# Split parts copied straight into the score stacks, with rings of three PSUM banks and one bank for the diagonal blocks

## The diff under test

The split parts no longer pass through DRAM: for each of the six terms and each half of the heads, one copy takes a part from SBUF into its 8 rows of a stack. For that the projection columns are ordered by dimension in place of by head, and the far stacks get a second buffer. The A pass and all transposes and projections share a ring of three banks. The B pass has three banks in the decayed stream, with a fourth for the diagonal blocks of four heads, and four in the causal one. ScalarE takes a unit's exponentials after the copies of the next unit, and it issues the store of the result. Splits, projections and turns are moved to other units. Cut to its core:

```diff
-Q_RUNS = [(0, 3, 0), (3, 5, 0), (5, 6, 0)]
-K_RUNS = [(0, 3, 0), (3, 5, 1), (5, 6, 2)]
+Q_PARTS = [0, 0, 0, 1, 1, 2]
+K_PARTS = [0, 1, 2, 0, 1, 0]
...
-SPLIT_AT = {DECAYED: [(1, 6), (1, 9), (2, 2), (2, 6)], CAUSAL: [(1, 12), (2, 7)]}
...
+SPLIT_AT = {DECAYED: [(1, 0), (1, 3), (1, 6), (1, 9)], CAUSAL: [(1, 4), (1, 8)]}
...
+RING = 3
+BRING = {DECAYED: 3, CAUSAL: 4}
+DUP = 3
+STACK_LOADS = 2 * TERMS
...
+def ring_plan(ka, kp, kn):
+    plan, last, slot = {}, [None] * RING, 0
+    for g in range(GROUPS):
+        for u in range(UNITS):
+            if ka and (g, u) == (GROUPS - 1, UNITS - RING):
+                slot += -slot % RING
+            for name in ring_users(ka, kp, kn, g, u) + ([("a", g, u)] if ka else []):
+                plan[name] = slot % RING, last[slot % RING]
+                last[slot % RING] = name
+                slot += 1
+    return plan, last
...
-        far = sb("far", [P, 2, PAIRS, SEQ], BF16)
-        probs = sb("probs", [P, UNITS, SEQ + P])
+        far = [sb(f"far{i}", [P, 2, PAIRS, SEQ], BF16) for i in range(2)]
+        probs = sb("probs", [P, UNITS, SEQ])
+        dups = sb("dups", [P, QT, HEADS_PER_GROUP, P])
...
-        residual = x_in
+        residual = sb("residual", [P, QT, D])
...
+        ring = [pb(f"ring{i}", [P, SEQ]) for i in range(RING)]
+        ring_bf = [r[:, :].bitcast(BF16) for r in ring]
+        score_b = [pb(f"score_b{i}", [P, SEQ]) for i in range(4)]
...
-        score_a = [pb(f"score_a{i}", [P, SEQ]) for i in range(2)]
-        score_b = [pb(f"score_b{i}", [P, 2 * SEQ]) for i in range(2)]
...
+        def b_bank(grp, u):
+            b, g, par, kind = grp
+            n = 64 * b + UNITS * g + u
+            if kind == CAUSAL:
+                if decayed and isinstance(b, int) and b == decayed and g == 0 and u < BRING[CAUSAL]:
+                    return score_b[u % 4], 64 * b
+                return score_b[u % 4], n + 1 - BRING[CAUSAL]
+            near_end = g == 0 and u < 2 and par == 0
+            return score_b[(UNITS * g + u + par) % 3], n - 1 if near_end else n - 2
...
+            def load_stack(p, kind, par, i):
 
                 wait_apart(sp, sp_passed, part2_ready, tensors_before(p, kind) + i + 1)
                 k = STACKS[kind][i]
-                dst = t["scratch"][par, k].rearrange("h d n s -> (h d) n s")
-                for first, end, part in Q_RUNS if k in (Q_UP, Q_DOWN) else K_RUNS:
-                    n = end - first
-                    src = parts[:, i, 0:n, :] if k in (Q_UP, Q_DOWN) else \
-                        parts[:, i, part:part + 1, :].to_broadcast([P, n, SEQ])
-                    sp.dma_start(dst[:, first:end, :], src).then_inc(parts_stored, 16)
-            def load_stack(par, k, p0, p1, signal):
-                src = t["scratch"][par, k].rearrange("(c e) d n s -> e (d n) c s", e=2)
+                loaded = near_loaded if k in (Q_UP, K_DOWN) else far_loaded
                 for odd in range(2):
-                    sp.dma_start(stacked(par, k, odd, TERM_ROWS)[:, p0:p1, :], src[odd, :, p0:p1, :])\
-                      .then_inc(signal, 16)
-            def load_near(p, kind, par):
-                wait_apart(sp, sp_passed, parts_stored, 48 * (tensors_before(p, kind) + len(STACKS[kind])))
-                wait_apart(sp, sp_passed, b_scored, 64 * (p - 1))
-                load_stack(par, Q_UP, 0, PAIRS, near_loaded)
-                load_stack(par, K_DOWN, 0, PAIRS, near_loaded)
-            def load_far(b, g, par):
-                wait_apart(sp, sp_passed, b_scored, 64 * (b - 1) + UNITS * (g + 1))
-                wait_apart(sp, sp_passed, far_loaded, 16 * FAR_LOADS * (GROUPS * b + g))
-                load_stack(par, Q_DOWN, 2 * g, 2 * g + 2, far_loaded)
-                load_stack(par, K_UP, 2 * g, 2 * g + 2, far_loaded)
+                    rows = stacked(par, k, odd, TERM_ROWS)
+                    for n, part in enumerate(Q_PARTS if k in (Q_UP, Q_DOWN) else K_PARTS):
+                        sp.dma_start(rows[HD * n:HD * (n + 1), :, :], parts[HALF * odd:HALF * (odd + 1), i, part, :])\
+                          .then_inc(loaded, 16)
...
+                if kn:
+                    wait_apart(sp, sp_passed, b_scored, 64 * b)
+                    load_stack(p, kn, 1 - par, 0)
+                    load_stack(p, kn, 1 - par, STACKS[kn].index(K_DOWN))
...
+                if kn == DECAYED:
+                    load_stack(p, kn, 1 - par, STACKS[kn].index(Q_DOWN))
+                    load_stack(p, kn, 1 - par, STACKS[kn].index(K_UP))
...
-                h, n = HEADS_PER_GROUP * g + j, 64 * b + UNITS * g + u
-                wait(pe, b_exped, n - 1)
+                h = HEADS_PER_GROUP * g + j
+                ps, exped = b_bank(grp, u)
+                wait(pe, b_exped, exped)
...
-                ps, cut = score_b[u % 2], P * (kt + 1)
-                keys = slice(P * kt, cut)
+                    if kind == DECAYED and g == 0:
+                        pe.wait_ge(far_loaded, 16 * 2 * STACK_LOADS * (b + 1))
+                keys = slice(P * kt, P * (kt + 1))
                 if kind == DECAYED:
 
-                    nc.tensor.matmul(ps[:, SEQ - cut:SEQ], head_rows(par, K_DOWN, h, ROWS)[:, keys],
-                                     head_rows(par, Q_UP, h, ROWS)[:, 0:cut], start=True, stop=True)
-                    nc.tensor.matmul(ps[:, SEQ:2 * SEQ - P * kt], head_rows(par, K_UP, h, ROWS)[:, keys],
-                                     head_rows(par, Q_DOWN, h, ROWS)[:, P * kt:SEQ], start=True, stop=True)\
-                      .then_inc(b_scored, 1)
+                    def own_keys(i):
+                        own = HEADS_PER_GROUP * g + i
+                        return nc.tensor.matmul(score_b[DUP][:, P * i:P * (i + 1)],
+                                                head_rows(par, K_DOWN, own, ROWS)[:, keys],
+                                                head_rows(par, Q_UP, own, ROWS)[:, keys], start=True, stop=True)
+                    if j == 2:
+                        own_keys(0)
+                        own_keys(2).then_inc(dup_even, 1)
+                    if kt > 0:
+                        nc.tensor.matmul(ps[:, 0:P * kt], head_rows(par, K_DOWN, h, ROWS)[:, keys],
+                                         head_rows(par, Q_UP, h, ROWS)[:, 0:P * kt], start=True, stop=True)
+                    last = nc.tensor.matmul(ps[:, P * kt:SEQ], head_rows(par, K_UP, h, ROWS)[:, keys],
+                                            head_rows(par, Q_DOWN, h, ROWS)[:, P * kt:SEQ], start=True, stop=True)
+                    if j == 3:
+                        pe.wait_ge(dup_even, 16 * b + QT * g + kt + 1)
+                        own_keys(1)
+                        last = own_keys(3)
+                    last.then_inc(b_scored, 1)
                 else:
-                    nc.tensor.matmul(ps[:, SEQ:2 * SEQ - P * kt], head_rows(par, K_DOWN, h, ROWS)[:, keys],
+                    nc.tensor.matmul(ps[:, 0:SEQ - P * kt], head_rows(par, K_DOWN, h, ROWS)[:, keys],
...
+                def take(name):
+                    at, user = plan[name]
+                    if user:
+                        wait_released(user, b, kn)
+                    elif kp:
+                        wait(pe, a_maxed, 64 * b + 1 + at - RING)
+                    elif ka and left[at]:
+                        wait_released(left[at], b - 1, first_kind)
+                    return at
...
+            def exponentials(grp, u):
+                b, g, _, kind = grp
+                kt, j = divmod(u, HEADS_PER_GROUP)
+                wide = SEQ if kind == DECAYED else SEQ - P * kt
+                ps, _ = b_bank(grp, u)
+                act.wait_ge(b_scored, 64 * b + UNITS * g + u + 1)
+                if j == 0:
+                    wait(act, pv_done, 16 * b + 4 * g + kt - 3)
+                if j == HEADS_PER_GROUP - 1 and kind == DECAYED:
+                    nc.scalar.activation(dups[:, kt, :, :].rearrange("p j q -> p (j q)"), score_b[DUP][:, :], ACT.Exp)
+                nc.scalar.activation(probs[:, u, 0:wide], ps[:, 0:wide], ACT.Exp).then_inc(b_exped, 1)
+            def store_result(q, kind):
+                act.wait_ge(y_ready, q + 1)
+                dst = t["x1"][q] if kind == DECAYED else t["h"][q - decayed]
+                act.dma_start(dst.rearrange("(t p) d -> p t d", p=P), y[:, :, :]).then_inc(y_stored, 16)
...
+                        if late:
+                            exponentials(*late)
+                        late = (now, u) if now else None
...
+                if kp:
+                    store_result(q, kp)
```

More of the change, by code:

```diff
@@ L104, in scored, with ring_users @@
     return (b, g - 1, par, ka) if ka else None
+def ring_users(ka, kp, kn, g, u):
+    users = []
+    maxed = ka if g else kp
+    if maxed and u == MAX_TURN_AT[maxed]:
+        users.append(("maxt", g))
+    if u == HEADS_TURN_AT and flushed(0, g, 0, ka, kp):
+        users.append(("heads", g))
+    for name, kind, at in (("xt", kn, TURN_AT.get(kn)), ("q", kn, QUERIES_AT.get(kn)),
```

(153 more changed lines are left out.)

280 lines of the change are left out of this document (114 added, 166 removed).

## The computation

```python
# layer 1: attention with a decay on the scores, in a residual with layernorms
q = ln(x) @ Wq; k, v = latent(ln(x)) @ W_up_k, latent(ln(x)) @ W_up_v
scores = clip(q @ k.T * scale) * exp(-1e-4 * abs(i - j))
x = x + ln((softmax(scores) @ v) @ Wo)
# layer 2: causal attention with rotary embeddings, then 8 experts, top 2
h = ln(x) + causal_attention(rmsnorm(ln(x), g1))
x = x + ln(h + experts(rmsnorm(h, g2)))
```

## Where the time went without the edit

| | us |
|---|---|
| median of 3 runs | 2893.49 (2886.65 to 2893.83) |
| profiled execution, its own time | 2879.59 |
| its span in the trace | 2877.8 |
| busy: PE, DVE, ACT, POOL | 2040.1 (71%), 1778.5 (62%), 1534.6 (53%), 1245.7 (43%) |
| 300 to 1000 us, decayed stream | 648 units |
| 1300 to 1850 us, causal stream | 607 units |

### Its profile

One profiled execution on the slowest core, in us unless ns is written; L12 is line 12 of the kernel. 1 busy time (PEld: TensorE's weight loads), 2 busy tenths in 40 slices (PEclk: granted clock), 3 DMA queues, 4 the chain that ended last, 5 costly groups with the idle time before them and its releaser, 6 DMA issues. The chain is left out here.

```text
span 2877.8 us, 60395 instructions
## 1 busy us (share of the span) xinstructions
PE 2040.1 (71%) x15467; PEld 894.6 (31%) x15467; DVE 1778.5 (62%) x6149; ACT 1534.6 (53%) x2969; POOL 1245.7 (43%) x2130
## 2 busy tenths in 40 slices
PE   3888888888888888887788878888811114888830
PEld 1233223322222223222222222222211113777730
DVE  3788778777778787676666766766433333444433
ACT  1687777777777777665555655655511112333322
POOL 1355444444444454443333433433235553444445
PEclk9999999999999999889877988987755556999975
DMA  4344344444434443234322342343030003444433
GB/s 112 94 118 115 102 103 124 106 113 101 113 101 116 106 109 78 64 76 93 68 63 64 88 84 64 74 88 69 14 106 30 31 30 115 137 142 144 138 101 117
DMA packets 238590, 266.81 MB, mean 93 GB/s; under 512 B 22247, under 2 KB 200249, under 8 KB 238073
## 3 DMA queue, kind: packets, MB, share of 16 engines
q1 hardware_dynamic: 229144, 244.09, 33.1%
q0 software_dynamic: 9088, 18.89, 1.9%
HBM read 149.24 MB, written 115.20 MB: 92 GB/s over the span
## 5 line engine op out<-in xcount | busy, mean ns | idle before, releaser
L615 ACT ACTIVATE probs<-score_b 128x640 f32<-128x640 f32 (+4 forms) x2048 | 1114.1, 568 | 640.9 <-PE score_b L470 357.6
L742 DVE CUSTOM_DVE_ANT_0 junk<-score_a,decay 128x512 bf16<-128x512 f32 x1024 | 683.7, 686 | 230.4 <-PE score_a L447 218.1
L447 PE MATMUL score_a<-near 48*128 48x512 bf16 (+3 forms) x1552 | 567.6, 379 | 236.8 <-DVE maxima L742 156.2
L488 PE MATMUL heads_sum<-probs,values 128*9 128x256 f32 (+3 forms) x6144 | 562.9, 472 | 0.1
L447 PEld LDWEIGHTS score_a<-near 48*128 48x128 bf16 x1552 | 146.1, 95 | 793.2 <-DVE maxima L742 557.9
L742 DVE CUSTOM_DVE_ANT_0 junk<-score_a,causal 128x128 bf16<-128x128 f32 (+3 forms) x528 | 252.3, 488 | 197.2 <-PE score_a L447 173.7
L470 PE MATMUL score_b<-near 51*128 51x512 bf16 (+3 forms) x1024 | 310.6, 344 | 82.1 <-ACT probs L615 78.5
L868 POOL TENSOR_SCALAR_AFFINE_SELECT probs<-probs 128x512 f32<-128x512 f32 x256 | 163.1, 637 | 436.9 <-ACT probs L615 436.5
L861 POOL TENSOR_SCALAR_AFFINE_SELECT probs<-probs 128x512 f32<-128x512 f32 x256 | 175.7, 686 | 370.8 <-ACT probs L615 370.7
L464 PE MATMUL score_b<-near 51*128 51x128 bf16 (+3 forms) x1024 | 306.9, 309 | 2.3 <-ACT probs L615 1.4
L466 PE MATMUL score_b<-far 51*128 51x512 bf16 (+3 forms) x1024 | 295.8, 303 | 0.0
(11 more groups left out here) (201 smaller groups left out, 3241.9 us busy)
## 6 DMA issues: line engine op xcount, KB each, us to landing
near<-split_terms SPq DMA_DIRECT2D x128, 384.0 KB, 7.9
split_terms<-parts SPq DMA_DIRECT2D x96, 384.0 KB, 2.9
split_terms<-parts SPq DMA_DIRECT2D x96, 256.0 KB, 3.1
far<-split_terms SPq DMA_DIRECT2D x256, 96.0 KB, 2.4
params<-in_expert_params SPq DMA_DIRECT2D x39, 576.0 KB, 4.7
split_terms<-parts SPq DMA_DIRECT2D x96, 128.0 KB, 3.2
rows<-gathered_rows SPq DMA_DIRECT2D x39, 264.0 KB, 2.7
x_in<-in_x SPq DMA_DIRECT2D x32, 256.0 KB, 3.0
```

Source lines behind the costliest of these rows:

```text
L447: nc.tensor.matmul(ps[:, 0:keys], head_rows(par, Q_UP, h, TERM_ROWS)[:, P * qt:P * (qt + 1)], head_rows(par, K_DOWN, h, TERM_ROWS)[:, 0:ke ...
L488: last = nc.tensor.matmul(heads_sum[32 * j:32 * j + HD + 1, first:end], values[par][:, kt, HEADS_PER_GROUP * g + j, :], probs[:, slot, at: ...
L615: nc.scalar.activation(probs[:, u, 0:wide], score_b[u % 2][:, first:first + wide], ACT.Exp).then_inc(b_exped, 1)
L742: nc.vector.tensor_tensor_reduce(out=junk[:, u % 4, 0:keys], in0=ps[:, 0:keys], in1=table, scale=1.0, scalar=NEG, op0=op, op1=ALU.max, acc ...
```

## Measured

New time over old: 1.158, so slower.

The changed kernel takes 3350.15 us (median; 3328.89 to 3362.95) against 2892.09 us for the kernel before in the same runs: a ratio of 1.158, 95% interval 1.152 to 1.164. It was forecast at 2775 us.

What follows compares the result with a forecast made beforehand. No single engine was taken as the limit: engines wait for each other in lockstep. Gains of 95 us decayed and 55 us causal, less 30 us for the queue, made 120 us less: 2775 us, between 2660 and 2890.

Steps and rivals of the forecast that it cites:

- 95 us in the decayed stream: Decayed stream: a little under half of VectorE's wait taken back, 60 us in 700, about 95 us over the stream.
- 75 us in the causal one: Causal stream: 32.4 us in ten batches from the stack wait, as much again from rings less the lost A bank.
- 20 us in the causal stream where copies crowd: Causal stream: 20 us taken off the 75 us gain for crowding copies, leaving 55 us.
- 30 us in the decayed one for late copies in the queue: Decayed stream: maxima copies behind 24 stack copies at some 0.5 us each, 2 us late per batch, 30 us in all.
- the way to the other side: Both streams: maxima copies and next x 8 us late per decayed batch, 4 per causal; about 190 us, near 2930; slower: 0.16.
- the sum: Whole kernel: 95 us decayed gain plus 55 us causal gain minus 30 us for the queue, 120 us less.
- The forecast's mechanism: A and B passes: a third bank each, so one late release need not stop both; decayed gain about 95 us.
- the fourth B bank against the lost A bank: Causal stream: B gets four banks, A three instead of four; rings less that loss gain as much as the stacks' 32.4 us.
- The 3 us per causal batch for the stacks: Causal stream: the wait on the stacks goes away, 3 us a batch, 32.4 us in ten batches.

## Looking back

### Why the prediction was wrong

The forecast was 2775 us: deeper banks and shorter waits were to win 95 us in the decayed stream and 75 us in the causal one, less 20 us in the causal stream where copies crowd and 30 us in the decayed one for late copies in the queue. The kernel took 3350 us, 458 us more than before.

**Main cause: the maxima copies come late behind 24 stack copies on the one SyncE queue.** The forecast saw this and sized it at 2 us per decayed batch, 30 us in all, and at 20 us in the causal stream; as the way to the other side it gave 8 us per decayed and 4 us per causal batch, 190 us. With only the order of the copies changed, at most 12 of them ahead of any maxima copies, the kernel took 3035 us, 315 us less: 9.1 us per decayed batch and 10.6 us per causal one. Three things were mis-sized. An issue was put at 0.5 us from large loads (four in 2.03 us), where these take 0.68 us (24 in 16.33 us), so 24 of them and the four maxima copies behind them (2.97 us) take 19.3 us, more than a group of 16 units took in the kernel before (16.9 us). The causal batches got little more than 1 us each in the sum, though their shorter groups (14.3 us) face the same 24 issues ahead of the third maxima copies (16.1 us), and they lost more each. And a late row stops more than one pass: TensorE runs in program order, so the B pass that waits holds the A pass and with it VectorE, whose wait grew from 137.6 to 218.9 us in 700 and was 148.8 us with the order changed.

**A step that was left out: the exponentials one unit late.** The diff shows that ScalarE takes a unit's exponentials after the copies of the next unit; the sum counted more exponential instructions and had no term for the delay. Taken out alone it saved 78 us; taken out after the copies were put in order, 96 us, all in the decayed stream (1198.3 to 1090.3 us). The likely reason is the bank of diagonals: emptied a unit later, it gives back the lead of the third bank, and TensorE's weight loads waited 67.7 us for it in 700, and 21.9 us without the delay. How far the copies may go ahead of the exponentials is a balance: with the exponentials ahead of the unit's copies, the kernel took 3027 us against 2897 with the copies ahead, since a copy that comes late holds one of three shared banks.

**The gain of 95 us in the decayed stream did not come.** With copies and exponentials in order (2897 us) the stream took 1070.7 us against 1081.9, 11 us less, and even these don't come from the rings: the kernel with the old banks and direct copies in the same decayed order (2928 us) took 1071.2 us for it. The forecast's mechanism did act: VectorE's wait for A scores fell from 137.6 to 93.4 us in 700. But its other waits took the gain back. VectorE's waits in the kernel of 2897 us, 300 to 1000 us:

```profile
DVE junk L873 <- PE ring L468: 93.4, 119, 2.1
DVE junk L873 <- issue: 27.6, 10, 4.6
DVE y L933 <- POOL y_rstd L1035: 21.1, 11, 1.9
DVE scaled L915 <- ACT parts L747: 8.3, 20, 0.5
DVE scaled L826 <- PE ring L615: 1.3, 5, 0.3
```

They sum to 151.7 us. In the kernel before its five largest waits were 137.6 for scores, 12.2 for y, 3.7, 1.9 and 1.1, which is 156.5 us. To take a share of one wait as gain was the wrong step: the engine's whole idle time hardly moved.

**The gain in the causal stream was spent beforehand.** The forecast counted the fourth B bank against the lost A bank as a win. On top of copies and exponentials in order, giving the A ring four banks and the B pass three saved 34 us (2896.8 to 2862.6 us) and halved TensorE's wait for VectorE (181.7 to 88.7 us in 550): the A bank that the change took away was worth more than the fourth B bank. Even so the stream was only level with the kernel before (912.7 and 915.0 us). The 3 us per causal batch for the stacks were won and lost again: in the changed kernel TensorE no longer waited for them, but it waited 117.4 us in ten batches for the maxima rows behind them. With the maxima copies ahead and a ring of four it waited 33.1 us for the stacks in ten batches, against 29.1 us in the kernel before. On the one queue one of the two came late in each order tried.

**The clock fell too, and the order of the copies did not bring it back in the decayed stream.** The granted clock, from 300 to 1000 us, of the kernel before, of the changed one, of the one with only the copies in another order (3035 us) and of the one with exponentials in turn as well (2939 us); the columns are busy us of PE, PEld, DVE, ACT and POOL, granted clock, DMA share, GB/s:

```profile
300.00:1000.00 700.00, 574.59 (x5141) 206.53 (x5141) 540.29 (x1705) 522.45 (x851) 334.70 (x616) 0.96 0.42 107
```

```profile
300.00:1000.00 700.00, 549.15 (x4698) 226.43 (x4699) 451.06 (x1425) 429.61 (x839) 274.20 (x510) 0.85 0.28 51
```

```profile
300.00:1000.00 700.00, 597.86 (x5099) 243.13 (x5097) 488.30 (x1536) 468.42 (x918) 299.68 (x561) 0.86 0.30 55
```

```profile
300.00:1000.00 700.00, 599.09 (x5615) 250.53 (x5608) 532.24 (x1691) 516.79 (x1007) 329.26 (x612) 0.94 0.33 60
```

It fell from 0.96 to 0.85, was still 0.86 when the late rows were gone, and came to 0.94 only with the exponentials in turn; the mean A-pass matmul took 395, 428, 430 and 400 ns. So the 9.1 us per decayed batch that the order of the copies gave back are not the clock's, while part of what the exponentials cost may be; how much was not measured apart. In the causal stream, from 1400 to 1900 us, it fell from 0.83 to 0.73 and stayed at 0.73 with the ring of four, though that stream was level with the kernel before. The Trainium skill, "TensorE: Matmul & The Clock Gate", in the part on the HAM clock gate, says that the default state is throttled and that activity releases the throttle. The trace agrees only in part: 0.85 stands in the run in which TensorE waited up to 11.4 us for the maxima rows, but 0.86 also in the run in which that wait was gone.

What stays open is whether another queue for the maxima copies would do as well as another order, which wasn't tried, and what keeps the clock of the causal stream down.

### What to carry to other kernels

A copy that is small and late on the path is priced by what stands ahead of it on its queue, in issues and not in bytes: less traffic (191.36 in place of 266.81 MB here) didn't help when more issues stood in front of it. Where several engines wait for each other in lockstep, count the whole idle time of the engine that sets the pace, not one of its waits, since here a deeper ring moved the wait elsewhere (156.5 us in all before, 151.7 us after). Before a bank is moved from one pass to another, look which of the two waits is the larger in that stage: the same seven banks, dealt 4 to the ring of the A pass and 3 to the B pass in place of 3 and 4, made a difference of 34 us in the causal stream.

### What the runs showed of the hardware that was not expected

- A copy of 64 KB from 64 partitions into 8 took 0.68 us to issue (24 in 16.33 us), though a load of 256 KB of x took 0.40 us on the same queue: the cost of an issue did not follow its bytes.
- Four copies of 6 KB each took 2.97 us to issue (1.54 + 1.43), more than a third of what 12 stack copies take (8.13 us).
